# Two expert results added to z: VectorE's sums moved to TensorE, and the norm that follows fused

**Trace summary.** One profiled execution on the slowest core, in us unless ns is written; L12 is line 12 of the kernel. 1 busy time (PEld: TensorE's weight loads), 2 busy tenths in 40 slices (PEclk: granted clock), 3 DMA queues, 4 the chain that ended last, 5 costly groups with the idle time before them and its releaser, 6 DMA issues. The chain is left out here.

```text
span 1582.1 us, 28194 instructions
## 1 busy us (share of the span) xinstructions
PE 1369.8 (87%) x8800; PEld 1150.4 (73%) x8801; DVE 755.6 (48%) x2135; ACT 472.5 (30%) x1293; POOL 409.2 (26%) x501
## 2 busy tenths in 40 slices
PE   6999999787687999638999999999689859999994
PEld 4777777557666999527777777778459749989893
DVE  3555555539843000265465564565537433434333
ACT  2555555223213444200011110101124114444441
POOL 3111111135321222152011021121038213333331
PEclk9999999788888999859999999999889859999997
DMA  6111111060016666427020110200000046876874
GB/s 208 48 43 50 50 50 40 2 212 1 0 34 187 202 195 205 137 92 230 28 81 0 54 53 0 80 28 1 1 0 1 27 137 209 252 231 239 247 223 150
DMA packets 105349, 159.20 MB, mean 101 GB/s; under 512 B 20648, under 2 KB 81994, under 8 KB 105296
## 3 DMA queue, kind: packets, MB, share of 16 engines
q1 hardware_dynamic: 100880, 146.46, 29.8%
q0 software_dynamic: 4416, 12.06, 2.2%
HBM read 149.28 MB, written 9.18 MB: 100 GB/s over the span
## 5 line engine op out<-in xcount | busy, mean ns | idle before, releaser
L1850 PEld LDWEIGHTS ps<-e_xT,e_win 128*128 128x128 f32 x2208 | 257.0, 195 | 20.3 <-issue 18.9
L1850 PE MATMUL ps<-e_xT,e_win 128*128 128x128 f32 x2208 | 260.7, 279 | 11.3 <-DMA e_bin<-in_L_ffn_bg_dram 6.8
L1861 PE MATMUL ps<-w_second,e_hT 128*128 x736 | 166.5, 379 | 0.0
L1861 PEld LDWEIGHTS ps<-w_second,e_hT 128*128 128x128 f32 x736 | 136.3, 190 | 16.6
L2035 DVE SCALAR_TENSOR_TENSOR e_hT<-e_tanh,e_gelu 128x128 f32<-128x128 f32 x184 | 58.8, 319 | 163.8 <-ACT e_tanh L1894 162.0
L1891 ACT ACTIVATE e_gelu<-ps,e_bin 128x128 f32<-128x128 f32 x184 | 67.6, 368 | 139.1 <-PE ps L1850 130.5
L1275 PEld LDWEIGHTS ps<-sa_qT,sa_ctxT 128*128 128x128 f32 x768 | 91.3, 197 | 11.9 <-DVE sa_qT L1435 6.7
L1275 PE MATMUL ps<-sa_qT,sa_ctxT 128*128 128x128 f32 x768 | 93.5, 282 | 6.7 <-DVE sa_qT L1435 4.0
L1312 PE MATMUL ps<-sa_weight,sa_rows 128*128 128x128 f32 x768 | 96.6, 280 | 0.0
L1897 ACT ACTIVATE e_hT<-ps,e_bin 128x128 f32<-128x128 f32 x184 | 67.6, 368 | 91.1 <-PE ps L1850 78.7
L1312 PEld LDWEIGHTS ps<-sa_weight,sa_rows 128*128 128x128 f32 x768 | 92.7, 197 | 0.0
(11 more groups left out here) (293 smaller groups left out, 2567.3 us busy)
## 6 DMA issues: line engine op xcount, KB each, us to landing
e_win<-in_L_ffn_W_dram SPq DMA_DIRECT2D x23, 1024.0 KB
e_win<-in_L_ffn_Wi_dram SPq DMA_DIRECT2D x23, 1024.0 KB, 8.6
e_win<-in_L_ffn_Wg_dram SPq DMA_DIRECT2D x23, 1024.0 KB, 9.5
ca_ctxT<-in_ctxT_dram SPq DMA_DIRECT2D x32, 257.0 KB, 2.9
sa_ctxT<-in_ctxT_dram SPq DMA_DIRECT2D x16, 514.0 KB, 4.3
w_second<-in_L_ffn_W_dram SPq DMA_DIRECT2D x8, 1024.0 KB, 12.3
sa_rows<-in_ctx_dram SPq DMA_DIRECT2D x32, 256.0 KB, 3.7
w_second<-in_L_ffn_Wo_dram SPq DMA_DIRECT2D x8, 1024.0 KB, 11.9
```

Source lines behind the costliest of these rows:

```text
L1850: last = nc.tensor.matmul(ps[:, HB + n % 4, i * SLOT:(i + 1) * SLOT], w[:, par, c, n * P:(n + 1) * P], xT[:, c, :], start=c == 0, stop=c = ...
L1861: last = nc.tensor.matmul(ps[:, YB, 0:D], hT[:, par, n, :], k.w_second[:, one, n, :].rearrange("p e d -> p (e d)"), start=n == 0, stop=n = ...
```

**Timings so far.**

| what | value |
|---|---|
| time, median of three | 1583.37 us (1582.35 to 1586.62) |
| profiled execution, its own time | 1583.89 us |
| span of that execution | 1582.1 us |
| TensorE busy, weight loads | 1369.8 us (87%), 1150.4 us (73%) |
| VectorE, ScalarE, GpSimd busy | 755.6 us, 472.5 us, 409.2 us |
| DMA, mean over the span | 101 GB/s |

**Computes.**

```python
z = _layernorm(x)                                    # computed in the stage before
top2_vals, top2_idx = jax.lax.top_k(jnp.einsum('btd,de->bte', z, Wg) + bg, 2)
scores = jax.nn.softmax(top2_vals, axis=-1)
combine = jnp.einsum('btk,btke->bte', scores, jax.nn.one_hot(top2_idx, E))
h = jax.nn.gelu(jnp.einsum('btd,edh->bteh', z, W1) + b1, approximate=False)
y = jnp.einsum('bteh,ehd->bted', h, W2) + b2
r = z + jnp.einsum('bted,bte->btd', y, combine)
mu = jnp.mean(r, axis=-1, keepdims=True)
var = jnp.mean(jnp.square(r - mu), axis=-1, keepdims=True)
x = x + (r - mu) * jax.lax.rsqrt(var + LN_EPS) * gamma + beta
```

**Change tried.** The two shares of each token are written by GpSimd into sixteen diagonal matrices of 128 by 128 while the slots run. After the loads TensorE forms z + diag(share1) first + diag(share2) second in PSUM, three products for each tile. VectorE takes statistics from PSUM, does (sum - mean) * gamma in one operation into a spare buffer, and x + that * rstd in a second, which is the residual add. Beta is added to x ahead of the slots. The loads of the second half are issued by ScalarE's queue instead of SyncE's, in both stages of experts.

```diff
@@ -1615,8 +1615,10 @@
 
         if not gated:
             residual, fold = Residual(nc, k, name), Fold(nc, k, sb, mixed)
-            mix_ready, mix_stats, mix_mean, mix_var, mix_rstd, mix_norm, mix_scaled = (
-                sem(n) for n in ("mix_ready", "mix_stats", "mix_mean", "mix_var", "mix_rstd", "mix_norm", "mix_scaled"))
+            diag_ready, mix_done, mix_stats, mix_mean, mix_var, mix_rstd, mix_scaled = (
+                sem(n) for n in ("diag_ready", "mix_done", "mix_stats", "mix_mean", "mix_var", "mix_rstd", "mix_scaled"))
+            shares_ready, beta_added = sem("shares_ready"), sem("beta_added")
+            diag = lanes
         else:
             x_ready, x_stored = sem("x_ready"), sem("x_stored")
         route_loaded, z_stored, small_loaded = k.loaded[name], sem("z_stored"), sem("small_loaded")
@@ -1648,6 +1650,15 @@
         fb_names = ("bi", "bg") if gated else ("b1",)
         out_b = "bo" if gated else "b2"
 
+        def load_mixed(eng, way):
+            for par in range(2):
+                eng.wait_ge(y_stored[par], 16 * ((SLOTS + 1 - par) // 2))
+            for q in range(QUARTERS):
+                lo = way * B * S + q * each * P
+                eng.dma_start(mixed[way][:, q * each:(q + 1) * each, :],
+                              k.y_rows.ap()[lo:lo + each * P, :].rearrange("(t p) d -> p t d", p=P)
+                              ).then_inc(mixed_loaded[q], 16)
+
         with nc.Block() as block:
             @block.sync
             def _(sp):
@@ -1695,14 +1706,7 @@
                     for par in range(2):
                         load_ahead(pair * 2 + par, par)
                 load_ahead(SLOTS - 3, 0)
-                for par in range(2):
-                    sp.wait_ge(y_stored[par], 16 * ((SLOTS + 1 - par) // 2))
-                for q in range(QUARTERS):
-                    for way in range(2):
-                        lo = way * B * S + q * each * P
-                        sp.dma_start(mixed[way][:, q * each:(q + 1) * each, :],
-                                     k.y_rows.ap()[lo:lo + each * P, :].rearrange("(t p) d -> p t d", p=P)
-                                     ).then_inc(mixed_loaded[q], 16)
+                load_mixed(sp, 0)
                 if gated:
                     for q in range(QUARTERS):
                         lo, hi = q * each, (q + 1) * each
@@ -1784,6 +1788,12 @@
                         half_bias(s + 1, 1 - par)
                     if s >= gated:
                         scatter(s - gated, (s - gated) % 2)
+                    if not gated and s < 2 * NT:
+                        way, t = s // NT, s % NT
+                        if s == 0:
+                            pool.wait_ge(shares_ready, 1)
+                        nc.gpsimd.tensor_tensor(diag[:, s, :], k.ident, (share1, share2)[way][:, t:t + 1].broadcast_to([P, P]),
+                                                ALU.mult).then_inc(diag_ready, 1)
                 if not gated:
                     for t in range(NT):
                         pool.wait_ge(mix_mean, t + 1)
@@ -1864,6 +1874,16 @@
                     last.then_inc(y_done, 1)
                 per_slot(pe, body)
                 if not gated:
+                    pe.wait_ge(diag_ready, 2 * NT)
+                    pe.wait_ge(y_ready, SLOTS)
+                    for t in range(NT):
+                        nc.tensor.matmul(ps[:, t, 0:D], k.ident, k.z[:, t, :], start=True, stop=False)
+                        if t % each == 0:
+                            pe.wait_ge(mixed_loaded[t // each], 16 * 2)
+                        nc.tensor.matmul(ps[:, t, 0:D], diag[:, t, :], mixed[0][:, t, :], start=False, stop=False)
+                        nc.tensor.matmul(ps[:, t, 0:D], diag[:, NT + t, :], mixed[1][:, t, :], start=False, stop=True
+                                         ).then_inc(mix_done, 1)
+                    pe.wait_ge(mix_scaled, NT)
                     residual.tensor(pe)
 
             @block.scalar
@@ -1899,6 +1919,7 @@
                     if has_next:
                         rows_out(s + 1)
                 per_slot(act, body)
+                load_mixed(act, 1)
                 if not gated:
                     residual.scalar(act)
 
@@ -1986,7 +2007,11 @@
                 dve.wait_ge(exp_ready, 1)
                 order.after(nc.vector.tensor_scalar(gap[:, :], share2[:, :], 1.0, None, ALU.add))
                 order.after(nc.vector.reciprocal(share1[:, :], gap[:, :]))
-                order.after(nc.vector.tensor_tensor(share2[:, :], share2[:, :], share1[:, :], ALU.mult))
+                last = nc.vector.tensor_tensor(share2[:, :], share2[:, :], share1[:, :], ALU.mult)
+                if gated:
+                    order.after(last)
+                else:
+                    last.then_inc(shares_ready, 1)
 
                 def sum_out(s, pair, par):
                     dve.wait_ge(y_done, s + 1)
@@ -2073,6 +2098,9 @@
                     row_shift(s, pair, par)
                 else:
                     fold.vector(dve, order)
+                    dve.wait_ge(small_loaded, 16 * 2)
+                    nc.vector.tensor_tensor(k.x[:, :, :], k.x[:, :, :], beta[:, :].unsqueeze(1).broadcast_to([P, NT, D]),
+                                            ALU.add).then_inc(beta_added, 1)
                     per_slot(dve, plain_body)
 
                 def mix(way, t, src, dst):
@@ -2091,40 +2119,28 @@
                         for t in own:
                             mix(1, t, k.x, k.x).then_inc(x_ready, 1)
                 else:
-                    dve.wait_ge(small_loaded, 16 * 2)
-                    nc.vector.tensor_tensor(k.x[:, :, :], k.x[:, :, :], beta[:, :].unsqueeze(1).broadcast_to([P, NT, D]),
-                                            ALU.add)
-                    sum_ = mixed[0]
-                    for n in range(NT + 6):
+                    scaled = k.zT[:, :, :].rearrange("p c n -> p (c n)").rearrange("p (t d) -> p t d", d=D)
+                    dve.wait_ge(beta_added, 1)
+                    for n in range(NT + 2):
                         if n < NT:
-                            mix(0, n, k.z, sum_).then_inc(mix_ready, 1)
+                            dve.wait_ge(mix_done, n + 1)
+                            nc.vector.bn_stats(k.stats[:, n, :], ps[:, n, 0:D]).then_inc(mix_stats, 1)
                         t = n - 1
-                        if 0 <= t < NT:
-                            dve.wait_ge(mix_ready, n + t + 1 if n < NT else NT + t)
-                            mix(1, t, sum_, sum_).then_inc(mix_ready, 1)
-                        t = n - 2
-                        if 0 <= t < NT:
-                            dve.wait_ge(mix_ready, 2 * t + 3 if t < NT - 1 else 2 * NT)
-                            nc.vector.bn_stats(k.stats[:, t, :], sum_[:, t, :]).then_inc(mix_stats, 1)
-                        t = n - 3
                         if 0 <= t < NT:
                             dve.wait_ge(mix_stats, t + 1)
                             nc.vector.bn_aggr(k.mean_var[:, t, :], k.stats[:, t, :]).then_inc(mix_mean, 1)
-                        t = n - 5
+                        t = n - 2
                         if 0 <= t < NT:
-                            dve.wait_ge(mix_rstd, t + 1)
-                            nc.vector.tensor_scalar(sum_[:, t, :], sum_[:, t, :], k.mean_var[:, t, 0:1],
-                                                    k.rstd[:, t:t + 1], ALU.subtract, ALU.mult).then_inc(mix_norm, 1)
-                        t = n - 6
-                        if 0 <= t < NT:
-                            dve.wait_ge(mix_norm, t + 1)
-                            nc.vector.tensor_tensor(sum_[:, t, :], sum_[:, t, :], gamma[:, :], ALU.mult
-                                                    ).then_inc(mix_scaled, 1)
-                    dve.wait_ge(mix_norm, NT)
+                            dve.wait_ge(mix_mean, t + 1)
+                            nc.vector.scalar_tensor_tensor(out=scaled[:, t, :], in0=ps[:, t, 0:D], scalar=k.mean_var[:, t, 0:1],
+                                                           in1=gamma[:, :], op0=ALU.subtract, op1=ALU.mult
+                                                           ).then_inc(mix_scaled, 1)
 
                     def add(t):
+                        dve.wait_ge(mix_rstd, t + 1)
                         dve.wait_ge(mix_scaled, t + 1)
-                        return nc.vector.tensor_tensor(k.x[:, t, :], k.x[:, t, :], sum_[:, t, :], ALU.add)
+                        return nc.vector.scalar_tensor_tensor(out=k.x[:, t, :], in0=scaled[:, t, :], scalar=k.rstd[:, t:t + 1],
+                                                              in1=k.x[:, t, :], op0=ALU.mult, op1=ALU.add)
                     residual.vector(dve, add)
 
 
```

**After the run.** Run time stayed within half a per cent, up by 0.39%.

The changed kernel took 1591.66 us, the median of ten runs (1589.76 to 1594.28); the kernel before, measured beside it, took 1585.78 us (ten runs, 1582.35 to 1589.11). The ratio is 1.0039, with a 95% interval of 1.0028 to 1.0049: about 6 us slower. The profiled execution took 1592.29 us, its span was 1590.5 us, 8.4 us more than before.

The account below looks back on a forecast made before the run. VectorE was taken to set the pace at the end of the first experts, its statistics then waiting for TensorE. 3.8 less 0.5 plus 0.5 gave about 3.8 us, so 1579.5 us, range 1575.5 to 1584.5.

Parts of the forecast that it names:

- the path of the sum: Ends of the first experts and of the kernel: 3.8 us gained, less 0.5, plus 0.5, about 3.8 us in all.
- The strongest way to a slower kernel: End of first experts: TensorE at half clock through all 23 products, ending near 686.6; adds about 3.8 us later, 1587.5 us.
- TensorE's products: End of first experts, from 666.8: six products in about 5 us at half clock, seventeen in 7.3 us, done about 679.
- The first residual add: End of first experts: it would start at about 680.8 where it was 684.56, 3.8 us gained.
- Moving the beta add ahead of the slots and writing the diagonals while they run: First experts: both go where VectorE and GpSimd are idle, so they cost nothing on the path.
- The residual adds with three operands: End of first experts: the eight adds, now the three-operand kind, give back about 0.5 us.
- The second load queue: Last stage: VectorE waits 1.48 us for the second pair; loads run near the DMA engines' limit, so 0.5 us saved.

**Why the prediction was wrong.**

The main cause of the measured outcome is the place of VectorE's code. The change makes VectorE's program for the first experts 21 instructions shorter, and thereby moves the unchanged loop of the next stage, slot attention, to a place where its code (302 instructions) doesn't stay loaded: each time the loop goes back to its start, packets of instructions have to be fetched. At each of these two back edges VectorE stands still for 2.9 to 3.1 us and then 0.95 us while instructions come in, TensorE waits and its clock falls to half, and the edge takes 16.73 and 16.36 us instead of 11.00: 11.1 us for the two. With 21 instructions added to the changed kernel that do nothing but put the loop back, it took 1580.56 us instead of 1591.66; against the kernel before measured beside each, that is from 5.9 us slower to 4.0 us faster. In the kernel before, 107 such instructions brought the stall about (1.0054 times its time), and 128 did not (0.9976).

The prediction was 1579.5 us, 3.8 us less than the 1583.37 us it started from; against the kernel before measured beside it the changed kernel was 5.9 us slower. The step that failed is the path of the sum: it has terms for the end of the first experts and for the end of the kernel, and everything between them stands in it at nothing, without a reason given. In data and semaphores the stages between did only move along, but not in the place of their code, and their two back edges cost 11.1 us. The strongest way to a slower kernel that it named did not happen: TensorE's clock was to stay at half through all products, for 1587.5 us, and it rose.

With the code put back in place the changed kernel was 4.0 us faster than the kernel before, near the 3.8 us forecast. That is in part luck: in its trace the end of the first experts is 4.2 us shorter (33.30 us instead of 37.49), of which 1.8 us is an earlier start of the loads that the sum did not have, and 1.6 us is lost again where TensorE's clock fell behind the second back edge.

The terms of the sum, one by one, in the changed kernel's trace:

- TensorE's products would go at half clock for some 5 us and then at full clock, and would end about 679 us. The levels and their order were right: products 0.85 us apart, then 0.43 us apart, with a granted clock of 0.53 from 663 to 674 us and 1.00 from there to 682.4. They ended at 680.70 us; part of that is that they began at 667.60 instead of 666.8 us. (The price of 0.43 us a product was read from a row that begins after the first of its 16 passes: all 16 took 3.62 us, not 3.40. It held all the same.)
- The first residual add would come 3.8 us earlier. From the first work on loaded data to that add took 17.77 us before and 14.79 us after: 2.98 us gained, 0.8 us less than forecast.
- Moving the beta add ahead of the slots and writing the diagonals while they run would be free. The slots did run no slower: the changed kernel was 2.4 us behind ahead of them, in code that the change doesn't touch, and 2.4 us behind at the last one. But the move was worth 1.76 us: in the kernel before this add, 2.28 us long, ran while GpSimd issued the last scatter, and that issue took 2.77 us instead of 0.97, so that the loads left 4.92 us after the last sum and now leave 3.16 us after it. The trace of the kernel before shows it; the sum left it out.
- The residual adds with three operands would give back 0.5 us. The stretch from the first add to the last copy grew from 11.27 to 11.75 us, 0.48 us.
- The second load queue would save 0.5 us at the end of the kernel. In the trace of the changed kernel VectorE's wait of 1.48 us for the second pair of loads is gone, and from the last sum to the end of the span took 17.18 us instead of 18.49: 1.31 us gained. But single executions differ as much here: with the same two queues the changed kernel with its code put back still waited 0.20 and 0.54 us and took 18.07 us, and with one queue the kernel before took 17.82 us with 107 added instructions and 18.69 with 128. So the size of this term is not shown.

Together, in the trace of the changed kernel, the end of the first experts became 4.1 us shorter, from 37.49 to 33.38 us, and the end of the kernel 1.3 us. All of it, and more, was lost at two branches of the stage between them.

**What to carry to other kernels.**

When an edit adds or removes instructions on an engine, the long loops behind it move too; compare the back edges of those loops in the two traces, and look for idle time put down to "issue" on the loop's first line and for more packets of instructions. If a loop falls into a bad place, a few instructions that do nothing, put where the engine is idle, can move it back: 21 of them were worth about 10 us here (from 5.9 us slower than the kernel before to 4.0 us faster). And an edit that is shorter in its own stage isn't disproved by a slower total: compare stage by stage before it is thrown away.

**What the runs showed of the hardware.**

- A loop of 302 instructions on VectorE ran through its back edge in 0.34 to 0.42 us of "issue" when it started at instruction 601 or 729, and took 2.9 to 3.2 us, with 0.95 to 1.02 us more soon after, when it started at 580 or 708. With that, ten packets of 8 KB of instructions came in on queue 14 between 820 and 1060 us, against none or one.
- Behind a stall of 3.85 us of TensorE the clock fell to half, and the next four products took 3.78 us instead of 1.98. It fell at all four edges where VectorE's code was loaded, in two kernels, and at one of the six others.
- An elementwise add of VectorE, 128 by 2048, held up the issue of a scatter by GpSimd: 2.77 us in the one trace where both ran side by side, 0.97 us in the four where they did not.
